# Four-layer image block: one scan instruction for both halves of a layer-2 state, with softplus summed on TensorE

## What was changed

In layer 2 both halves of a unit are scanned by one instruction over 1024 elements. At the seam the step of time is overwritten with 1e33, so that the exponential gives a decay of zero there; ScalarE adds the carried state of the second half, times its true decay, to the drive at that column (`seam`, 128x1, one a unit except in the first chunk of a direction). The sum of softplus's two parts goes from GpSimd to TensorE (`sum_dt2`, four matmuls a chunk), with a copy from PSUM by ScalarE (`copy_dt2`); its projections are made two chunks ahead. The six states whose product GpSimd makes are others. In layer 3 the last chunk's output and variance have PSUM banks of their own. Half of the first norm's statistics are taken before the meeting of the engines, and the semaphores of layers 1 and 2 are cleared during later scans.

```diff
-POOL_STATES = (1, 4, 6, 9, 12, 14)
+POOL_STATES = (1, 3, 6, 8, 11, 13)
...
+        LIM = sb("LIM", 2); AT2 = sb("AT2", 2 * SN)
...
+            def out_bank(s, j):
+
+                return bank(3 if j == NCH - 1 else 7)
+
+            def var_bank(s, j):
+
+                return bank(4 if j == NCH - 1 else 5)
...
+            def seam(s, k):
+
+                return (NT, 1) if k < 2 else (NT - 1, 0)
+
+            def long(s, u):
+
+                lo = s.banks(u)[0]
+                return PS[:, lo:lo + 2, :].rearrange("p b l -> p (b l)")
+
+            def prepares(s, g):
+
+                return sum(2 if v % NCH else 1 for v in range(g + 1))
...
+                        if i == 16:
+                            for t in past_layer1:
+                                e.sem_clear(t)
...
+            past_layer1 = [k_proj, k_copied, k_max, k_shift, k_exp, qv_proj, v_copied, q_shifted, q_exp, q_norm, kT_made,
+                           kT_copied, qT_made, qT_copied, ctx_made, ctx_masked, m2_made, m2_ready, f_trans, f_transc,
+                           f_spec, f_specn, f_specp, f_mix, f_mixc, f_mixT, f_mixTc, f_inv, f_sum, h_proj, h_reluA,
+                           h_reluV, spec_loaded]
+            past_layer2 = [S2.rows_ready, S2.rows_copied, S2.rows_stored, S2.dt_raw, S2.softplus, S2.dt_steps, S2.dt_made,
+                           S2.dt_summed, S2.prepared, S2.seamed,
+                           S2.du_ready, S2.decay, S2.drive, S2.scanned, S2.carried, S2.weighed_dve, S2.weighed_pool,
+                           S2.summed, S2.y_taken, *S2.b_loaded, *S2.c_loaded, conv_done, conv_act, px_made, px_copied,
+                           dw_done, dw_act, y_mean, y_cent, y_sq, y_var, y_rstd, y_norm]
...
+                        if i == 12:
+                            for t in past_layer2:
+                                e.sem_clear(t)
...
-                for s in persistent + [sample_done]:
-                    e.sem_clear(s)
+                for s in persistent + x_loaded[0:2] + [sample_done]:
+                    if s not in past_layer1 and s not in past_layer2:
+                        e.sem_clear(s)
...
+            nc.gpsimd.memset(LIM[:, 0:1], 1e33).then_inc(lim_set, 1)
+            nc.gpsimd.memset(LIM[:, 1:2], -1e-30).then_inc(lim_set, 1)
...
-                def sum_dt(g, h):
-
-                    e.wait_ge(S.dt_steps, 4 * g + 2 * h + 2)
-                    e.wait_ge(S.softplus, 12 * g + 6 * h + 6)
-                    dt = S.DT[g % 2][:, ch(h)]
-                    nc.gpsimd.tensor_tensor(dt, dt, S.LE[:, ch(h)], ADD).then_inc(S.dt_made, 1)
...
-                sum_dt(0, 0)
-                sum_dt(0, 1)
...
-                        if n == 8:
-                            sum_dt(g + 1, 0)
-                        if n == 11:
-                            sum_dt(g + 1, 1)
-                        if n == 12:
-                            make_du(g + 1)
+                    if g + 1 < KDIR * NCH and n == 12:
+                        make_du(g + 1)
...
             def rows2(g, h):
 
-                if h == 0 and g:
-                    e.wait_ge(S2.dt_steps, 4 * g)
+                if g:
+                    e.wait_ge(S2.dt_made, 2 * g - 1)
                 k = g // NCH
-                o = S2.like(bank(6), g)[0:40, 0]
+                o = S2.like(bank(7), g)[0:40, 0]
                 mm(o, XP2[:, 40 * (2 * k + h):40 * (2 * k + h + 1)], S2.cols(BIG1, g)[:, h], h == 0, h == 1)\
                     .then_inc(S2.rows_ready, 1)
 
             def steps2(g, h):
 
                 e.wait_ge(S2.rows_copied, g + 1)
+                if g:
+                    e.wait_ge(S2.dt_made, 2 * g)
                 at = P * (2 * (g // NCH) + h)
                 mm(bank(7 - h), DTW2[32:32 + RANK, at:at + P], S2.R[32:32 + RANK, :]).then_inc(S2.dt_raw, 1)
 
+            def sum_dt2(g, h):
+
+                e.wait_ge(S2.softplus, 12 * g + 6 * h + 6)
+                e.wait_ge(S2.dt_steps, 4 * g + 2 * h + 2)
+                mm(bank(7 - h), EYE, S2.DT[g % 2][:, ch(h)], True, False)
+                mm(bank(7 - h), EYE, S2.LE[:, ch(h)], False, True).then_inc(S2.dt_summed, 1)
+
             def scan2():
                 S = S2
 
                 def project_z(i):
...
-                        if n < 2:
-                            rows2(g + 1, n)
-                        if n in (3, 4):
-                            steps2(g + 1, n - 3)
+                        if n == 5:
+                            sum_dt2(g + 1, 0)
+                        if n == 8:
+                            sum_dt2(g + 1, 1)
                     else:
                         project_z(n)
+                    if g + 2 < KDIR * NCH:
+                        if n == 9:
+                            for h in range(2):
+                                rows2(g + 2, h)
+                        if n == 12:
+                            for h in range(2):
+                                steps2(g + 2, h)
                     S.wait_weighed(e, u)
                     if n == 0 and g:
                         e.wait_ge(S.y_taken, g)
...
                 def project(j):
 
                     e.wait_ge(g3_gated, j + 1)
-                    if j >= 1:
+                    if j == NCH - 1:
+                        e.wait_ge(c3_act, NCH)
+                    elif j >= 1:
                         e.wait_ge(x_added, 3 * NCH + j)
-                    mm(bank(7), WO3[:, :], Y3[:, ch(j)]).then_inc(t_proj, 1)
+                    mm(S.out_bank(j), WO3[:, :], Y3[:, ch(j)]).then_inc(t_proj, 1)
...
 
-                for c in range(-3, NCH + 2):
+                for c in range(-3, NCH + 1):
                     for n in range(SN3):
                         u = SN3 * c + n
+                        if c == NCH:
+                            if n == 3:
+                                project(NCH - 1)
+                                project_out(NCH - 2)
+                            if n == 5:
+                                variance(NCH - 1)
+                            if n == 7:
+                                project_out(NCH - 1)
                         if n == 0 and S.has(c + 1):
...
                     if g:
-                        e.wait_ge(S2.dt_made, 2 * g)
+                        e.wait_ge(S2.dt_summed, 2 * g + h - 1)
                     act(S2.LE[:, ch(h)], S2.E, ACT.Ln, bias=vec["one"]).then_inc(S2.softplus, 1)
+
+            def copy_dt2(g, h):
+
+                e.wait_ge(S2.dt_summed, 2 * g + h + 1)
+                act(S2.DT[g % 2][:, ch(h)], bank(7 - h), ACT.Copy).then_inc(S2.dt_made, 1)
 
...
+                def prepare(g):
+
+                    k, c = g // NCH, g % NCH
+                    col, h = S.seam(k)
+                    step = S.DT[g % 2][:, col:col + 1]
+                    e.wait_ge(S.du_ready, g + 1)
+                    if c:
+                        at = (2 * k + h) * SN
+                        act(AT2[:, SN * (g % 2):SN * (g % 2 + 1)], AN2[:, at:at + SN], ACT.Exp,
+                            scale=step).then_inc(S.prepared, 1)
+                        e.wait_ge(S.prepared, S.prepares(g) - 1)
+                    act(step, LIM[:, 0:1], ACT.Copy).then_inc(S.prepared, 1)
+
+                def seam(u):
+
+                    k, c, n = S.of(u)
+                    g = u // SN
+                    col, h = S.seam(k)
+                    b = S.Q[u % 6][:, col:col + 1]
+                    e.wait_ge(S.drive, u + 1)
+                    e.wait_ge(S.carried, S.carried_by(u - SN))
+                    e.wait_ge(S.prepared, S.prepares(g) - 1)
+                    act(b, HST2[:, 2 * n + h:2 * n + h + 1], ACT.Identity,
+                        scale=AT2[:, SN * (g % 2) + n:SN * (g % 2) + n + 1], bias=b).then_inc(S.seamed, 1)
+
                 def decays(u):
 
                     k, c, n = S.of(u)
                     if n == 0:
-                        e.wait_ge(S.dt_made, 2 * (u // SN) + 2)
+                        e.wait_ge(S.prepared, S.prepares(u // SN))
                     if u >= 2:
                         if S.on_pool(u - 2):
                             e.wait_ge(S.scanned, u - 1)
...
+                prepare(0)
                 decays(0)
+                softplus2(1, 0, 0)
                 for u in range(S.units):
                     g, n = u // SN, u % SN
                     if u + 1 < S.units:
                         decays(u + 1)
                     if g + 1 < KDIR * NCH:
-                        if n == 2:
-                            split2(g + 1)
-                        if 4 <= n < 10:
-                            softplus2(g + 1, (n - 4) // 3, (n - 4) % 3)
+                        if n in (0, 2):
+                            softplus2(g + 1, 0, 1 + n // 2)
+                        if n in (4, 5, 7):
+                            softplus2(g + 1, 1, (n - 3) // 2)
+                        if n in (9, 10):
+                            copy_dt2(g + 1, n - 9)
+                        if n == 14:
+                            prepare(g + 1)
```

(95 more changed lines are left out.)

14 lines of the change are left out of this document (10 added, 4 removed).

## What the kernel has to compute

```python
# layer 2, N = 16 states, K = 4 directions, d = 256 channels, L = 4096 steps
dts = jnp.einsum('bkrl,kdr->bkdl', dts_r, dt_proj_w)
dt = jax.nn.softplus(dts + dt_proj_b[None, :, :, None])
A = -jnp.exp(A_logs).reshape(K, d, N)
def step(h, inp):
    dt_l, u_l, B_l, C_l = inp
    dA = jnp.exp(dt_l[..., None] * A)
    h = h * dA + (dt_l * u_l)[..., None] * B_l[:, :, None, :]
    y = jnp.einsum('bkdn,bkn->bkd', h, C_l)
    return (h, y)
# layer 3: the same recurrence (8 states), then
y = y * silu(z); x1 = y @ out_proj_w.T
x1 = (x1 - mu) * rsqrt(var + 1e-05) * gamma + beta
return _grouped_1x1(x1 * silu(_grouped_1x1(x, w2)), wout)
```

## Where the time went without the edit

| | |
|---|---|
| measured, median of three | 38971.14 us |
| the profiled execution's own time | 38973.72 us |
| its span | 38971.8 us |
| busy: VectorE, GpSimd, TensorE, ScalarE | 87%, 80%, 74%, 52% |
| a stretch of layer 2, 5892 to 5952 us: GpSimd, VectorE busy of 60 | 59.58 us, 58.43 us |
| layer 2's scan in the third sample | about 5220 to 6990 us |
| VectorE's product, 512 elements and 1024 elements | 0.69 us, 1.23 us |
| a ScalarE operation on 128x1 or 128x2 elements | 0.15 to 0.20 us |
| layer 3's last chunk: output summed from PSUM, input added last | 7300.52 us, 7317.76 us |

### Its profile

The page is one execution under the profiler, slowest core; times in us unless marked ns, Lnnn a source line. Parts: engine busy times, 40 slices in busy tenths (PEclk is TensorE's granted clock), DMA queues, the critical chain, the costliest instruction groups (busy, mean ns, idle before and its releaser), DMA issues. The chain is left out here.

```text
span 38971.8 us, 271091 instructions
## 1 busy us (share of the span) xinstructions
PE 28928.2 (74%) x61540; PEld 11465.7 (29%) x61540; DVE 33856.0 (87%) x33741; ACT 20211.0 (52%) x38037; POOL 30997.3 (80%) x14776
## 2 busy tenths in 40 slices
PE   7777777777777777777777777777777777777777
PEld 3232232322323223232232322323223232232322
DVE  8979889798897988979889798897988979889798
ACT  4545545455454554545545455454554545545455
POOL 6949869498694986949869498694986949869497
PEclk8898888988888888898888988888898898888988
DMA  3424334243342433424334243342433424334243
GB/s 114 151 95 151 137 111 151 96 152 135 112 151 96 152 134 111 151 96 151 136 112 151 95 152 134 111 151 95 152 136 112 152 96 152 134 113 151 96 152 134
DMA packets 1387318, 5029.11 MB, mean 129 GB/s; under 512 B 164272, under 2 KB 165816, under 8 KB 1381440
## 3 DMA queue, kind: packets, MB, share of 16 engines
q1 hardware_dynamic: 1385536, 5010.20, 37.0%
HBM read 4938.25 MB, written 71.30 MB: 129 GB/s over the span
## 5 line engine op out<-in xcount | busy, mean ns | idle before, releaser
L668 PE MATMUL PS<-WORK,CST 128*128 128x512 f32 x36096 | 19719.3, 690 | 8147.0 <-POOL WORK L561 7315.7
L550 POOL TENSOR_TENSOR WORK<-WORK,XN 128x1024 f32<-128x1024 f32 x8192 | 19311.4, 2395 | 324.6 <-ACT BIG L1050 324.6
L668 PEld LDWEIGHTS PS<-WORK,CST 128*128 128x128 f32 x36096 | 7495.5, 219 | 20640.2 <-POOL WORK L561 10104.7
L1050 ACT ACTIVATE PS<-WORK,AN 128x512 f32<-128x512 f32 x17408 | 11306.4, 679 | 1828.1 <-DVE WORK L1606 1024.8
L1598 DVE TENSOR_TENSOR_SCAN PS<-PS,HST,WORK 128x512 f32<-128x512 f32 x8960 | 10971.9, 1271 | 29.7 <-ACT PS L1050 16.1
L1598 DVE TENSOR_TENSOR_SCAN WORK<-PS,HST,WORK 128x512 f32<-128x512 f32 x5376 | 6583.5, 1267 | 0.0
L561 POOL TENSOR_TENSOR WORK<-WORK,CWIDE 128x1024 f32<-128x1024 f32 x2048 | 4888.4, 2387 | 117.4 <-issue 59.7
L1050 ACT ACTIVATE HST<-PS 128x2 f32<-128x2 f32 x5152 | 859.0, 167 | 6498.6 <-DVE WORK L1606 6063.0
L1606 DVE TENSOR_TENSOR WORK<-PS,WORK 128x1024 f32<-128x1024 f32 x3072 | 3762.1, 1225 | 105.1
L638 POOL MEMSET XN<- 128x66 f32 x32 | 4.9, 154 | 4158.8 <-DVE SM L1452 4036.2
L1050 ACT ACTIVATE WORK<-PS,DTB 128x512 f32<-128x512 f32 x2304 | 1555.8, 675 | 2103.9 <-DVE WORK L1563 1669.6
(11 more groups left out here) (161 smaller groups left out, 24604.0 us busy)
## 6 DMA issues: line engine op xcount, KB each, us to landing
XN<-xbc_rows SPq DMA_DIRECT2D x4096, 512.0 KB, 3.7
WORK<-xbc_rows SPq DMA_DIRECT2D x2816, 512.0 KB, 4.3
CWIDE<-xbc_rows SPq DMA_DIRECT2D x2304, 512.0 KB, 4.2
BIG<-in_spec_dram SPq DMA_DIRECT2D x32, 2048.0 KB, 12.1
X<-in_x_dram SPq DMA_DIRECT2D x68, 512.0 KB, 4.7
xbc_rows<-WORK SPq DMA_DIRECT2D x512, 64.0 KB, 3.1
out_dram<-X SPq DMA_DIRECT2D x64, 512.0 KB, 5.1
xbc_rows<-WORK SPq DMA_DIRECT2D x128, 32.0 KB, 1.6
```

The costliest lines, as they stand in the source:

```text
L550: nc.gpsimd.tensor_tensor(S.both(S.Q[u % 6]), S.both(S.DU[u // SN % 2]), S.wide(S.BW, u).unsqueeze(1).to_broadcast([P, 2, NT]), MUL).then_ ...
L668: return nc.tensor.matmul(o, w, r, start=start, stop=stop)
L1050: return nc.scalar.activation(o, i, f, **k)
```

## On the chip

Faster: a run takes 2.2% less time than it did.

The changed kernel takes 38099.84 us (median of four, 38092.58 to 38114.71) against 38966.42 us for the kernel before in the same series (38958.89 to 39000.97). The ratio is 0.9775, with a 95% interval of 0.976 to 0.9791: 867 us faster. The forecast was 37610 us, 1361 us faster; its range ended at 38050 us.

A forecast was written before the change was run, and what follows sets the result against it. GpSimd was taken to bound layer 2's scan, before and after. 74 us a sample there plus 11 at tail and boundary make 85, 1360 us in 16 samples: 37610 us, range 37330 to 38050.

The forecast's parts named there:

- GpSimd as the bound before: Layer 2's scan: GpSimd is the bound, busy 59.70 of 60 us, with VectorE close behind at 58.63.
- What GpSimd loses: Layer 2's scan: GpSimd loses softplus's two sums, 2 x 1.307 = 2.6 us busy, some 2.5 us of its period.
- What VectorE loses: Layer 2's scan: one scan of about 2.35 us replaces two of 1.271; a chunk loses about 2.1 us, VectorE needs 53.2.
- A period of 54.1 us a chunk: Layer 2's scan: a chunk falls from 56.43 to 54.1 us, GpSimd still the bound; 2.3 x 32 = 74 us a sample.
- TensorE has room: Layer 2's scan: TensorE, busy 44 of 60 us, has room for four more matmuls.
- The change of states: Layer 2's scan: GpSimd's last product comes one state earlier, so VectorE's output wait, 0.91 to 2.27 us a chunk, can shrink.
- the way to the other side: Seam between drive and scan: 3.5 us a chunk more for VectorE would return 1800 us, giving about 39400; slower: chance 0.03.
- Tail and boundary: Sample's end loses about 9 us, layer 3's tail about 4; with clears returning 1 or 2, 11 us a sample.
- clears inside the scans: Semaphore clears moved into the scans may return 1 or 2 us a sample.

## Review

### Why the forecast had the direction and missed the size

**The main cause of the gain: GpSimd lost two additions of softplus, 2.6 us busy a chunk, and VectorE lost enough to follow.** The scan stage of layer 2 became 53.4 us shorter in a sample of some 2430 us. With the two sums of softplus put back on GpSimd, the stage was as long as before the change (1789.12 against 1789.69 us) and the kernel took 38882.19 us. With the two scans a unit put back instead it was 1763.78 us and the kernel took 38496.99 us. So the sums on TensorE, with the rest of the change, bring 26 us without the single scan, the single scan brings nothing without the sums, and on top of them it brings another 27.5 us, because VectorE had become the bound.

**GpSimd as the bound before: right.** It was busy for 1771.15 of 1780 us of the stage, VectorE for 1728.11.

**What GpSimd loses: right.** The forecast took 2.5 us a chunk off it. Straight chunks took 55.5 us before; where GpSimd still sets them they take 53.0 to 53.3, as in the first chunks of the changed kernel and, without a wait of GpSimd, with its products put back on the states that had them before.

**What VectorE loses: mis-sized, though it did not decide the time.** The forecast estimated a fixed cost of 0.15 us an instruction, wrote a single scan of about 2.35 us and took 2.1 us off a chunk. These three do not fit together: 2 x 1.271 - 0.15 is 2.39, and 16 x 0.15 is 2.4. Measured from start to start a unit saves 0.11 us, and VectorE's work in a straight chunk without its waits went from 53.9 to 52.2 us, so by 1.7 us. The busy times say more (2 x 1271 against 2344 ns, 0.20 us), because two scans in a row overlap. The Trainium skill, on the page "VectorE: DVE Perf Modes", section "The TRN2 errata — SBUF-src ops pay a fixed extra latency per instruction", says that a single large tile pays the fixed cost once and many small ones pay it each, and gives (N+151)/0.96 ns for an fp32 addition of two tensors; the fixed part of that formula would be 157 ns, an estimate. The rows agree on the duration, 1225 ns for VectorE's products of 1024 elements by the formula's 1224; the saving of a merged scan, 0.11 us, is less than the fixed part.

**A period of 54.1 us a chunk, as the longest of the engines' own sums: this is the step that failed.** The forecast added up the work of each engine, took the longest sum as the chunk's length and expected 56.4 - 54.1 = 2.3 us less in each of 32 chunks, 74 us a sample. The stage gave 53.4 us, 51.5 in the mean over all samples, so 1.6 to 1.7 us a chunk. The forecast's chunk was a transposed one, and most of those went from 56.4 only to 54.9 us, though GpSimd alone would have allowed 53.8 (54.9 less its waits of 1.1 us). Of the straight ones, 55.5 us before, half came down to 52.7 to 54.0 us in the sample looked at, and the other half only to 54.5 to 55.1. That the mean over all chunks after the change, (6842.77 - 5163.73)/31 = 54.16 us, looks like the forecast's 54.1 is luck: the mean before was not 56.4 but (6995.13 - 5264.62)/31 = 55.82.

What lengthens a straight chunk is a loop of waits: GpSimd's last product, then TensorE's three sums, for which VectorE waits 1.9 us, then VectorE's way to state 6, for which GpSimd waits 1.1 us, then GpSimd's way to its next last product. Once round takes 54.6 us. TensorE, with a quarter of its time free, is in that loop because it had been idle for 3.42 us and then ran at a mean granted clock of 0.63: 12 matmul instructions took 8.50 us. With four instructions of zero weights in that idle time the clock was 1.00, the 12 took 5.42 us, most straight chunks fell to 53.1 us and the kernel to 37855.63 us, 244 us faster than the change. The changed kernel's own trace bears this out: of 14 straight chunks in a sample 2 to 12 take over 54.3 us, and the scan stage takes 1729.7 us in the sample with 2 and 1742.0 to 1743.4 us in those with 11 or 12. The Trainium skill, on the page "TensorE: Matmul & The Clock Gate", section "What's actually happening", says that the engine's default state is the throttled one and that activity releases it; the trace agrees: the clock was at 0.5 at the start of the sums behind the idle time and back at 1.0 some 6 us later, with the sums under way. The forecast's sentence that TensorE has room looked at its busy share alone. Taking the output one state later was no way out: VectorE's wait for it went, but TensorE's two banks stayed full, GpSimd waited 2 to 3 us a chunk, and the kernel took 38878.74 us.

In transposed chunks the clock explains little. There taking the output costs VectorE 2.4 instead of 1.2 us; with TensorE's idle time filled they take 54.2 and 54.9 us in turn, so about a third of the 1.1 us is of the same kind. What holds the rest was not isolated.

**The change of states: its sign was missed.** The forecast let GpSimd's last product come one state earlier to make the output ready sooner. With the products put back on the old states (1, 4, 6, 9, 12, 14) the kernel takes 38028.5 us, 71 us less than the changed kernel. Product 13 is followed by three sums, 8.50 us; product 14 of the old states by two, 5.6 to 6.6 us, VectorE waits 0.6 to 0.7 us for them, GpSimd waits for nothing, and straight chunks stay at 53.3 to 53.5 us. Whether the new states are the better ones once TensorE's idle time is filled was not run.

**The seam, feared as the way to the other side, costs nothing.** Without ScalarE's seam operation the kernel took 38151.19 us, not less than 38099.84, although each takes 0.377 us and not the 0.2 that was forecast. In transposed chunks VectorE's wait of 0.37 us for the decay went with it, and its wait for the output grew by 0.50 us instead.

**The convolutions before the scan: left out, +8.4 us.** The forecast said nothing of this stage. TensorE's instructions of the changed kernel between the convolutions, and the first scan:

```profile
5071.91 3.60 PE L702 MATMUL PS<-WORK,CST 128*128 128x512 f32 x8
...
5083.17 1.91 PE L702 MATMUL PS<-BIG,XP 128*40 128x512 f32 x4
...
5092.93 1.98 PE L702 MATMUL PS<-WORK,DTW 8*128 8x512 f32 x4
...
5106.51 2.30 DVE L1724 TENSOR_TENSOR_SCAN PS<-PS,WORK 128x1024 f32<-128x1024 f32 x1 [17.33 <-ACT PS L1123]
```

Before, once the first chunk's projections were made, TensorE ran 90 instructions of convolution in a row, ending at 5202.6, and VectorE waited 7.63 us for the first scan. Now chunk 0's sums of softplus and chunk 1's projections stand in that row, 3.6 + 1.9 + 2.0 = 7.5 us on the engine that bounds the stage, and VectorE waits 17.33 us. In the kernel with the sums of softplus on GpSimd the stage took 89.15 us, 3.4 less than the 92.58 of the changed kernel, which is the 3.6 us of the sums. The rest fits the projections made ahead, but no run undoes these. By this sample all of it costs 8.4 x 16 = 134 us.

**Tail and boundary: right in sum, with errors that cancel.** Forecast were 4 us for the tail and 9 for the boundary, less 2 for clears inside the scans; measured were 4.8 and 6.1. At the boundary VectorE's time between the last addition and the statistics behind the meeting went from 15.64 to 2.47 + 9.40 = 11.87 us, and these statistics take 2.4 us less. The clears inside the scans can't be told from the differences between samples: layer 3 takes 0.3 us more in the mean and 0.9 us less in this sample. 11 us were forecast and 10.9 came.

In sum, 85 us a sample were forecast and 59.0 came in the sample looked at: 20.6 us less in the scan stage, 8.4 lost in the convolutions, 3 gained where nothing was forecast. The mean over all samples is 55.1 us, because this sample's scan stage gained 53.4 us and the mean one 51.5, and layers 0, 1 and 3 do a little worse in the mean. Of the 20.6 us the lowered clock explains 15.5, as the run with the filled idle time shows (1720.79 against 1736.26 us); the other 5 are not explained by a run; the transposed chunks, which still take 54.2 and 54.9 us there, are where to look.

### What to carry to other kernels

When two engines are both busy for 97% or more, relieve both or expect half or nothing: undo each part alone to see which holds the other. The longest of the engines' sums is the least that a period can be, and not the period: for each kind of chunk look for a loop of waits without room in it, a lightly loaded engine among its links. Judge what a merged instruction saves by the distance between starts and not by busy times. Work that is started earlier to get it off one stage's path lies on another's: look which engine bounds the stage that it moves into.

### What the hardware showed that was not expected

- TensorE, busy for 78% of the stage, still lost its clock in every straight chunk of the loop: 12 matmul instructions took 8.50 us at a mean granted clock of 0.63 after 3.42 us idle, and 5.42 us at 1.00 after 1.71 us idle.
- Additional matmuls made the kernel faster: four more instructions in each chunk, 1.88 us on TensorE, and 244 us less in all.
- Two scans of 128x512 in a row, each 1.27 us busy, take 2.37 us from the first start to the start of the next scan; one of 128x1024, 2.34 us busy, takes 2.26 us.
- A ScalarE operation on 128x1 with scale and bias taken from memory takes 0.377 us; a copy of 128x2 from PSUM takes 0.166 us.
